# Dividing the subtraction of logarithms between VectorE and GpSimd in the count stage of a graph network

## The chip, the cores and the metric

The kernel runs on one core of a Trainium2 chip. The metric is device time in microseconds of one execution of the whole program, input to output. The kernel before was run three times: 5163.15 us in the median, 5148.55 to 5177.3.

## The reference

The program computes two rounds of a network over 3125 nodes with 256 features and 100000 directed edges: graph attention plus a token mixer, then a mixture of experts, each added to the features. The graph attentions (one in the first round, three in the second) all use the same edges plus a self-loop on every node:

```
src, dst = concat(edge_src, 0..N-1), concat(edge_dst, 0..N-1)
e     = leaky_relu(al_s[src] + al_d[dst], 0.2)
ee    = exp(e - segment_max(e, dst)[dst])
alpha = ee / (segment_sum(ee, dst)[dst] + 1e-16)
out   = segment_sum(h[src] * alpha, dst)
```

The kernel does not gather along edges. It forms for every pair (destination, source) how many edges join them, a 3125 x 3125 matrix of counts, and attends densely: a pair with count n gets the weight n exp(e), a pair without an edge none. The exponent therefore needs the negative logarithm of the count, and a huge number (1e30) where the count is zero. That matrix of "lowered" values is written to HBM once and read again by every attention.

## The kernel before, in words

The stage that is changed is `stage_counts` (line 304). It works through T = 25 tiles. A tile is 125 partitions times 25 lists (the code calls them windows) of R = 125 numbers, so 3125 numbers a partition in float32, 1.56 MB.

For each tile t:

- VectorE (lines 322 to 331) makes four arrays of ones and zeros by comparing the edges' keys with the numbers 0 to 124 (line 327; two input tensors in SBUF, bf16, 3250 elements a partition). They are doubly buffered; before tile t it waits until TensorE has finished tile t-2 (`full`).
- TensorE (lines 333 to 346) multiplies them, list by list, into seven PSUM banks: the products are the counts. It waits for `hot` (the four arrays) and for each bank to be `free`.
- ScalarE (lines 348 to 363) reads each bank twice: line 360 writes the logarithm of the count into `ln`, line 361 writes 1e30 or 0 into `nl` (relu of 1e30 - 1e30 x count). Seven banks make 14 instructions. Then a drain signals `both_ready`. Both arrays hold two tiles, and before tile t ScalarE waits until the store of tile t-2, which used the same half, has landed (`nl_out`).
- VectorE (line 320, `lowered`) subtracts `ln` from `nl` in place, the whole tile in one instruction, and signals `nl_ready`. In VectorE's program this stands behind the four comparisons of tile t+1: the order is comparisons of t+1, subtraction of t, comparisons of t+2, and so on.
- SP (lines 364 to 370) waits for `nl_ready` and stores the tile to HBM in two DMAs (`tile_dma`, lines 65 and 66: 112 partitions, then 13).

GpSimd has no work in this stage. The order on each engine is the order of the code; nothing is scheduled by a planner. The stage ends when all stores have landed, and a barrier over all engines follows. Then a general version of the stage stands in the program, which is skipped for these inputs, and then the first statistics (line 501).

Elsewhere in the program, GpSimd does the last steps on a tile's rows in the attention stages: in the first, line 1118 adds a row tile to X, in the others line 1112 adds two arrays, while VectorE runs two-input instructions over 3125 elements (lines 978 and 983), with a drain behind each.

Of the kernel before, what the change touches and what calls it, by code (L numbers as in the profile page):

```python
# [5 lines left out]
ALU = mybir.AluOpType  # L6
# [9 lines left out]
T = N // R  # L16
# [46 lines left out]
def tile_dma(eng, dst, src, sem):  # L63

    eng.dma_start(dst[0:CUT], src[0:CUT]).then_inc(sem, 16)
    eng.dma_start(dst[CUT:R], src[CUT:R]).then_inc(sem, 16)
# [235 lines left out]

def stage_counts(nc, m, K, own, ownw, steps):

    with Stage(nc, "counts") as s:
        ohb, ohq = s.sb("ohb", [P, 2, 2, PAIRS, R, 2], BF16), s.sb("ohq", [P, 2, 2, PAIRS, QW, 2], BF16)
        nl, ln = s.sb("nl", [R, 2, T, R]), s.sb("ln", [R, 2, T, R])
        ps = s.ps("ps", 7)
        neg = s.sb("neg", [R, 2])
        hot, full, free, both_ready, nl_ready = s.sem("hot"), s.sem("full"), s.sem("free"), s.sem("both_ready"), s.sem("nl_ready")  # L310
        nl_out = [s.sem(f"nl_out{n}") for n in range(2)]
        block = s.block()

        @block.vector
        def _(dve):
            numbers = steps.unsqueeze(1).to_broadcast([P, PAIRS, R, 2])

            def lowered(t):
                dve.wait_ge(both_ready, t + 1)
                nc.vector.tensor_tensor(nl[:, t % 2], nl[:, t % 2], ln[:, t % 2], ALU.subtract).then_inc(nl_ready, 1)  # L320
            for t in range(T):
                if t > 1:
                    dve.wait_ge(full, (t - 1) * 7)
                for c in range(2):
                    for oh, c0 in ((ohq, 0), (ohb, 2)):
                        code = K[:, c0 + c, t, :].rearrange("p (x y) -> p x y", y=2).unsqueeze(2).to_broadcast([P, PAIRS, R, 2])
                        last = nc.vector.tensor_tensor(oh[:, t % 2, c], code, numbers, ALU.is_equal)
                last.then_inc(hot, 1)
                if t > 0:
                    lowered(t - 1)  # L330
            lowered(T - 1)

        @block.tensor
        def _(pe):
            for t in range(T):
                pe.wait_ge(hot, t + 1)
                for j, windows in JOBS:
                    w0, nw = windows[0], len(windows)
                    if t > 0:
                        pe.wait_ge(free, (t - 1) * 7 + j + 1)  # L340
                    nc.tensor.matmul(ps[0:R, j, 0:nw * R], own[:, t, :], ownw[:, w0:w0 + nw, :].rearrange("p w b -> p (w b)"), start=True, stop=False)
                    for x, w in enumerate(windows):
                        for c in range(2):
                            last = nc.tensor.matmul(ps[0:R, j, x * R:(x + 1) * R], ohq[:, t % 2, c, w // 2, :, w % 2], ohb[:, t % 2, c, w // 2, :, w % 2],
                                                    start=False, stop=(x == nw - 1 and c == 1))
                    last.then_inc(full, 1)

        @block.scalar
        def _(act):
            nc.scalar.activation(neg[:, 0:1], m.ones[0:R, 0:1], ACT.Copy, scale=NEG)  # L350
            nc.scalar.activation(neg[:, 1:2], m.ones[0:R, 0:1], ACT.Copy, scale=TINY)
            nc.scalar.drain()
            for t in range(T):
                if t > 1:
                    act.wait_ge(nl_out[t % 2], (t // 2) * 32)
                for j, windows in JOBS:
                    act.wait_ge(full, t * 7 + j + 1)
                    w0, nw = windows[0], len(windows)
                    counted = ps[0:R, j, 0:nw * R].rearrange("p (w b) -> p w b", b=R)
                    nc.scalar.activation(ln[:, t % 2, w0:w0 + nw, :], counted, ACT.Ln, bias=neg[:, 1:2])  # L360
                    nc.scalar.activation(nl[:, t % 2, w0:w0 + nw, :], counted, ACT.Relu, bias=neg[:, 0:1], scale=-NEG).then_inc(free, 1)
                nc.scalar.drain().then_inc(both_ready, 1)

        @block.sync
        def _(sp):
            for t in range(T):
                sp.wait_ge(nl_ready, t + 1)
                tile_dma(sp, m.NLQ[:, t], nl[:, t % 2], nl_out[t % 2])
            for n, x in enumerate(nl_out):
                sp.wait_ge(x, 32 * len(range(n, T, 2)))  # L370
# [2150 lines left out]
def build(nc, a, out):  # L2521
# [12 lines left out]
    with ExitStack() as ctx:  # L2534
# [19 lines left out]
        with ExitStack() as cx:  # L2554
# [13 lines left out]
            with ExitStack() as c:  # L2568
                K, steps = sb("K", [P, 4, T, TE], BF16, c)[:], sb("steps", [P, R, 2], BF16, c)[:]
                own, ownw = sb("own", [P, T, R], BF16, c)[:], sb("ownw", [P, T, R], BF16, c)[:]  # L2570
                stage_keys(nc, m, K, own, ownw, steps, X, x_rows, x_in)
                stage_counts(nc, m, K, own, ownw, steps)
# [116 lines left out]
```

## Time and profile before

| what | us |
|---|---|
| median of three runs | 5163.15 (5148.55 to 5177.3) |
| the profiled execution | 5160.48 |
| its span, first to last instruction | 5158.8 |
| busy: TensorE / VectorE / ScalarE / GpSimd | 4545.8 / 3174.7 / 2848.2 / 1417.0 |
| subtraction at line 320, 25 times | 85.4 busy, 33.6 idle ahead of it |

PE stands for TensorE, PEld for its loading of weights, DVE for VectorE, ACT for ScalarE, POOL for GpSimd, SP for the engine that issues most DMAs; a q behind a name is the engine's queue of instructions. An arrow `<-` in brackets names what ended the idle time just before an instruction. In a tensor operation `125x3125 f32` is partitions by elements a partition.

### The profile page before, as it was taken

The numbers are of one execution on the slowest core, as the hardware profiler recorded it, in microseconds if no ns is written. First come the engines' busy times: TensorE is split into PE (matmuls) and PEld (weight loads), VectorE is DVE, ScalarE is ACT, GpSimd is POOL, SyncE is SP. The second block draws the span as 40 slices with busy tenths as digits, with TensorE's granted clock in tenths as the row PEclk, the third lists the DMA queues.
The fourth block names the chain that finished last, engine by engine and source line by source line (L and its number), as shares of the span: only waits on it lengthen the run. The fifth ranks groups of instructions, "written<-read, shape, count | busy, mean of one in ns | idle before, by whom it ended". The sixth has DMA issues, their size and how long they took to land. (4 is left out here: it accounts for less than half of the span.)

```text
span 5158.8 us, 91254 instructions
## 1 busy us (share of the span) xinstructions
PE 4545.8 (88%) x34042; PEld 4131.4 (80%) x34042; DVE 3174.7 (62%) x2705; ACT 2848.2 (55%) x3889; POOL 1417.0 (27%) x1134
## 2 busy tenths in 40 slices
PE   3555668999999769987799999989999999799989
PEld 3443457999999769964599999978999999688755
DVE  6884322888788531126388888844888888255323
ACT  2662223777777433323077787753778777344332
POOL 0001000122122012210136656640666666100000
PEclk9776779999999789988899999999999999899989
DMA  3881011333333155540144344422443443454100
GB/s 93 137 135 20 3 44 26 97 98 98 86 96 94 56 175 185 184 135 11 39 114 103 101 102 106 103 68 76 105 106 93 106 106 94 118 135 111 29 17 20
DMA packets 199348, 467.51 MB, mean 91 GB/s; under 512 B 108564, under 2 KB 145951, under 8 KB 177016
## 3 DMA queue, kind: packets, MB, share of 16 engines
q1 hardware_dynamic: 179120, 428.36, 32.9%
q0 software_dynamic: 14016, 28.15, 2.2%
q10 hardware_dynamic: 5879, 6.17, 0.4%
q8 instruction: 258, 4.23, 0.4%
q14 instruction: 75, 0.61, 0.0%
HBM read 389.74 MB, written 72.83 MB: 90 GB/s over the span
## 5 line engine op out<-in xcount | busy, mean ns | idle before, releaser
L1161 PE MATMUL g2a_pso<-HX,g2a_wt 125*125 125x129 f32 x5000 | 603.4, 274 | 8.2 <-ACT g2a_wt L1045 4.4
L1161 PE MATMUL g1a_pso<-HX,g1a_wt 125*125 125x129 f32 x5000 | 602.7, 274 | 4.4 <-ACT g1a_wt L1045 3.3
L1161 PE MATMUL g0a_pso<-HX,g0a_wt 125*125 125x65 f32 x5000 | 593.5, 273 | 4.7 <-ACT g0a_wt L1045 3.3
L1161 PEld LDWEIGHTS g0a_pso<-HX,g0a_wt 125*125 125x125 f32 x5000 | 583.6, 193 | 5.0 <-ACT g0a_wt L1045 3.5
L1161 PEld LDWEIGHTS g2a_pso<-HX,g2a_wt 125*125 125x125 f32 x5000 | 576.8, 189 | 8.9 <-ACT g2a_wt L1045 4.8
L1161 PEld LDWEIGHTS g1a_pso<-HX,g1a_wt 125*125 125x125 f32 x5000 | 576.4, 189 | 4.9 <-ACT g1a_wt L1045 3.5
L1045 ACT ACTIVATE g0a_wt<-g0a_pst 125x1000 f32<-125x1000 f32 (+1 forms) x300 | 312.0, 1040 | 197.9 <-PE g0a_pst L1148 197.9
L978 DVE SCALAR_TENSOR_TENSOR g0a_x<-g0a_als,g0a_cd,HX 125x3125 f32<-125x3125 f32 x100 | 347.5, 3475 | 108.5 <-PE g0a_pst L1148 99.3
L978 DVE SCALAR_TENSOR_TENSOR g2a_x<-g2a_als,g2a_cd,g2a_as 125x3125 f32<-125x3125 f32 x100 | 357.7, 3577 | 83.2 <-PE g2a_pst L1148 73.2
L978 DVE SCALAR_TENSOR_TENSOR g1a_x<-g1a_als,g1a_cd,g1a_as 125x3125 f32<-125x3125 f32 x100 | 358.3, 3583 | 81.1 <-PE g1a_pst L1148 70.6
L1045 ACT ACTIVATE g1a_wt<-g1a_pst 125x1000 f32<-125x1000 f32 (+1 forms) x300 | 312.2, 1041 | 169.2 <-PE g1a_pst L1148 169.2
L1045 ACT ACTIVATE g2a_wt<-g2a_pst 125x1000 f32<-125x1000 f32 (+1 forms) x300 | 312.1, 1040 | 168.2 <-PE g2a_pst L1148 168.2
L983 DVE CUSTOM_DVE_ANT_0 g1a_x<-g1a_x,g1a_nl 125x3125 f32<-125x3125 f32 x100 | 344.7, 3447 | 19.6 <-issue 13.9
L983 DVE CUSTOM_DVE_ANT_0 g2a_x<-g2a_x,g2a_nl 125x3125 f32<-125x3125 f32 x100 | 344.0, 3440 | 20.3 <-issue 14.6
L983 DVE CUSTOM_DVE_ANT_0 g0a_x<-g0a_x,g0a_nl 125x3125 f32<-125x3125 f32 x100 | 341.5, 3415 | 20.4 <-issue 14.6
L1148 PE MATMUL g0a_pst<-C,g0a_x 125*125 125x125 f32 x2500 | 346.9, 284 | 3.6 <-ACT g0a_x L1037 3.6
L1037 ACT ACTIVATE g2a_x<-g2a_x,g2a_top 125x1000 f32<-125x1000 f32 (+1 forms) x300 | 346.5, 1156 | 3.8 <-DVEq L985 3.8
L1037 ACT ACTIVATE g0a_x<-g0a_x,g0a_top 125x1000 f32<-125x1000 f32 (+1 forms) x300 | 346.5, 1156 | 1.6 <-DVEq L985 1.6
L1037 ACT ACTIVATE g1a_x<-g1a_x,g1a_top 125x1000 f32<-125x1000 f32 (+1 forms) x300 | 346.5, 1156 | 1.5 <-DVEq L985 1.5
L1148 PE MATMUL g1a_pst<-C,g1a_x 125*125 125x125 f32 x2500 | 322.9, 273 | 3.6 <-ACT g1a_x L1037 3.6
L1148 PE MATMUL g2a_pst<-C,g2a_x 125*125 125x125 f32 x2500 | 322.3, 273 | 2.2 <-ACT g2a_x L1037 2.2
L1148 PEld LDWEIGHTS g0a_pst<-C,g0a_x 125*125 125x125 f32 x2500 | 306.4, 194 | 3.8 <-ACT g0a_x L1037 3.8
(463 smaller groups left out, 8141.9 us busy)
## 6 DMA issues: line engine op xcount, KB each, us to landing
g0a_nl<-lowered SPq DMA_DIRECT2D x50, 1367.2 KB
g1a_nl<-lowered SPq DMA_DIRECT2D x50, 1367.2 KB
g2a_nl<-lowered SPq DMA_DIRECT2D x50, 1367.2 KB
moe_wa<-in_L_ffn_W SPq DMA_DIRECT2D x56, 1024.0 KB, 4.9
lowered<-counts_nl SPq DMA_DIRECT2D x25, 1367.2 KB
g3a_nl<-lowered SPq DMA_DIRECT2D x25, 1367.2 KB
g0a_nl<-lowered SPq DMA_DIRECT2D x50, 158.7 KB
g1a_nl<-lowered SPq DMA_DIRECT2D x50, 158.7 KB
```

The costliest lines, as they stand in the source:

```text
L978: nc.vector.scalar_tensor_tensor(out=x[:, b, :], in0=als[:, h, :], scalar=cd[:, h:h + 1, ds(t, 1)].rearrange("p a b -> p (a b)"), in1=as2[ ...
L983: nc.vector.tensor_tensor_reduce(out=x[:, b, :], in0=x[:, b, :], in1=nl[:, (q + k // HG) % 2, :], scale=1.0, scalar=3e38, op0=ALU.add, op1 ...
L1037: nc.scalar.activation(x[:, b, c0:c1], x[:, b, c0:c1], ACT.Exp, bias=top[:, b:b + 1], scale=-1.0).then_inc(exped, 1)
L1045: nc.scalar.activation(wt[:, side, 0:n * R].rearrange("p (b n) -> p b n", b=banks), pst[0:R, 3 * side:3 * side + banks, 0:per * R], ACT.Co ...
L1148: last = nc.tensor.transpose(pst[0:R, 3 * side + j // per, col:col + R], x[:, ring(q, k), (a0 + j) * R:(a0 + j + 1) * R], m.ident[0:R, 0:R])
L1161: last = nc.tensor.matmul(pso[0:R, unit(q, 0, k) % 2, 0:F + 1], wt[:, side, j * R:(j + 1) * R], HX[:, a, q * HG + k % HG, :], start=(a == ...
```

## The change

The tile's 25 lists are divided: VectorE subtracts lists 0 to 18 (`MINE = 19`), 2375 elements a partition, and GpSimd lists 19 to 24, 750 elements a partition. GpSimd's instruction waits for the same semaphore, `both_ready`, and signals a new one, `rest_ready`. SP waits for both before it stores the tile.

```
+    MINE = 19
...
+        rest_ready = s.sem("rest_ready")
...
             def lowered(t):
                 dve.wait_ge(both_ready, t + 1)
-                nc.vector.tensor_tensor(nl[:, t % 2], nl[:, t % 2], ln[:, t % 2], ALU.subtract).then_inc(nl_ready, 1)
+                nc.vector.tensor_tensor(nl[:, t % 2, 0:MINE], nl[:, t % 2, 0:MINE], ln[:, t % 2, 0:MINE], ALU.subtract).then_inc(nl_ready, 1)
...
+        @block.gpsimd
+        def _(pool):
+            for t in range(T):
+                pool.wait_ge(both_ready, t + 1)
+                nc.gpsimd.tensor_tensor(nl[:, t % 2, MINE:T], nl[:, t % 2, MINE:T], ln[:, t % 2, MINE:T], ALU.subtract).then_inc(rest_ready, 1)
...
             for t in range(T):
                 sp.wait_ge(nl_ready, t + 1)
+                sp.wait_ge(rest_ready, t + 1)
                 tile_dma(sp, m.NLQ[:, t], nl[:, t % 2], nl_out[t % 2])
```

In the orders below a semaphore carries the name under which its number was first taken, in the stage that ran before: `codes_hot` is `both_ready` here, `codes_coded` is `full`. Line numbers after the change are two higher at line 320 and 327 (322 and 329).

GpSimd's program around the stage before: from the gather of the keys through four barriers straight to the norm.

```order
L234 DMA keys_win<-edge_copies,keys_at 125x256 x4
L57 UNCONDITIONAL_BRANCH
L59 ISA [waits barrier_Pool_Activation_PE_DVE_SP_gather] x4
L606 UNCONDITIONAL_BRANCH [waits barrier_Pool_Activation_PE_DVE_SP_gather]
L609 UNCONDITIONAL_BRANCH
```

The same place now:

```order
L57 UNCONDITIONAL_BRANCH
L59 ISA [waits barrier_Pool_Activation_PE_DVE_SP_gather]
L335 UNCONDITIONAL_BRANCH [waits barrier_Pool_Activation_PE_DVE_SP_gather]
L339 ISA
L339 TENSOR_TENSOR counts_nl<-counts_nl,counts_ln 125x750 [waits codes_hot] x25
L57 UNCONDITIONAL_BRANCH
L59 ISA [waits barrier_Pool_Activation_PE_DVE_SP_gather] x3
```

Between the first barrier and the other three GpSimd now has 25 subtractions, each behind ScalarE's drain of its tile; no other work of GpSimd is passed.

VectorE's program for one tile before, from the subtraction of tile 0 to that of tile 1:

```order
L320 TENSOR_TENSOR counts_nl<-counts_nl,counts_ln 125x3125 [waits codes_hot]
L327 TENSOR_TENSOR counts_ohq<-K,steps 128x3250 [waits codes_coded]
L327 TENSOR_TENSOR counts_ohb<-K,steps 128x3250
L327 TENSOR_TENSOR counts_ohq<-K,steps 128x3250
L327 TENSOR_TENSOR counts_ohb<-K,steps 128x3250
L320 TENSOR_TENSOR counts_nl<-counts_nl,counts_ln 125x3125 [waits codes_hot]
```

The same place now:

```order
L322 TENSOR_TENSOR counts_nl<-counts_nl,counts_ln 125x2375 [waits codes_hot]
L329 TENSOR_TENSOR counts_ohq<-K,steps 128x3250 [waits codes_coded]
L329 TENSOR_TENSOR counts_ohb<-K,steps 128x3250
L329 TENSOR_TENSOR counts_ohq<-K,steps 128x3250
L329 TENSOR_TENSOR counts_ohb<-K,steps 128x3250
L322 TENSOR_TENSOR counts_nl<-counts_nl,counts_ln 125x2375 [waits codes_hot]
```

Nothing moves on VectorE: the subtraction is shorter, and the four comparisons of the tile after next stand behind it as before, without a drain between.

## Rows read from the trace of the kernel before

**Rows 1.** Busy us of each engine by stretch; the counts stage, its steady part.

```profile
core 0: us, PE busy (x) PEld busy (x) DVE busy (x) ACT busy (x) POOL busy (x), PEclk, DMA share, GB/s
200.00:300.00 100.00, 57.97 (x495) 48.98 (x493) 92.29 (x44) 63.69 (x120) 0.00 (x0) 0.73 0.86 136
...
90.00:410.00 320.00, 161.14 (x1432) 136.51 (x1430) 269.99 (x152) 190.09 (x356) 0.00 (x0) 0.74 0.78 123
```

**Rows 2.** Timeline (start, duration, instruction, idle before): GpSimd's first work.

```profile
413.88 0.42 POOL L613 COPY XN<-nm_xn 125x256 f32 x1 [337.21 <-DVE nm_xn L572]
```

**Rows 3.** Waits in 90 to 410 us: total us, times, longest.

```profile
ACT counts_ln L360 <- DMA lowered<-counts_nl: 93.1, 22, 7.3
DVE counts_nl L320 <- ACTq L362: 33.6, 22, 9.1
...
SPq L65 <- DVE counts_nl L320: 183.3, 25, 20.1
```

**Rows 4.** Timeline: tile 9's buffer, one turn.

```profile
203.37 0.68 ACT L360 ACTIVATE counts_ln<-counts_ps,counts_neg 125x500 f32<-125x500 f32 x1 [3.39 <-PE counts_ps L344]
...
210.35 0.45 ACT L361 ACTIVATE counts_nl<-counts_ps,counts_neg 125x125 f32<-125x125 f32 x1
...
210.87 3.41 DVE L320 TENSOR_TENSOR counts_nl<-counts_nl,counts_ln 125x3125 f32<-125x3125 f32 x1 [0.37 <-ACTq L362]
...
214.20 1.84 DVE L327 TENSOR_TENSOR counts_ohq<-K,steps 128x3250 bf16<-128x3250 bf16 x1
214.31 0.32 SPq L65 DMA_DIRECT2D lowered<-counts_nl  x1
...
219.49 1.84 DVE L327 TENSOR_TENSOR counts_ohb<-K,steps 128x3250 bf16<-128x3250 bf16 x1
...
226.65 0.68 ACT L360 ACTIVATE counts_ln<-counts_ps,counts_neg 125x500 f32<-125x500 f32 x1 [3.62 <-DMA lowered<-counts_nl]
```

**Rows 5.** Timeline: ScalarE's first instruction of tiles 2 and 24.

```profile
123.30 0.68 ACT L360 ACTIVATE counts_ln<-counts_ps,counts_neg 125x500 f32<-125x500 f32 x1 [7.28 <-DMA lowered<-counts_nl]
...
376.08 0.68 ACT L360 ACTIVATE counts_ln<-counts_ps,counts_neg 125x500 f32<-125x500 f32 x1 [5.24 <-DMA lowered<-counts_nl]
```

**Rows 6.** DMA in 190 to 240 us: busy tenths in 40 slices; packets.

```profile
DMA  2499999961049999997089999991009999997019
...
DMA packets 13479, 6.73 MB, mean 135 GB/s; under 512 B 13475, under 2 KB 13475, under 8 KB 13475
```

**Rows 7.** Instructions on `nl`: duration ns min/median/max, first and last start.

```profile
L320 DVE TENSOR_TENSOR counts_nl<-counts_nl,counts_ln x25: 3408/3416/3417, 108.5 to 383.6; 125x3125 f32<-125x3125 f32 x25
```

**Rows 8.** Timeline: a small two-input VectorE instruction.

```profile
410.40 0.20 DVE L508 TENSOR_TENSOR st_half<-st_st 125x25 f32<-125x25 f32 x1
```

**Rows 9.** GpSimd's additions in the attention stages, by line, as rows 7.

```profile
L1118 POOL TENSOR_TENSOR X<-X,g0a_y x50: 452/3399/3623, 940.3 to 1744.4; 125x128 f32 x46, 125x128 f32<-125x128 f32 x4
...
L1112 POOL TENSOR_TENSOR g1a_y<-g1a_y,g1a_low x50: 721/727/3821, 2649.3 to 3440.2; 125x256 f32<-125x256 f32 x50
```

**Rows 10.** Timeline, first attention stage: VectorE and GpSimd side by side.

```profile
997.38 3.48 DVE L978 SCALAR_TENSOR_TENSOR g0a_x<-g0a_als,g0a_cd,HX 125x3125 f32<-125x3125 f32 x1 [1.06 <-PE g0a_pst L1148]
1000.97 3.42 DVE L983 CUSTOM_DVE_ANT_0 g0a_x<-g0a_x,g0a_nl 125x3125 f32<-125x3125 f32 x1
...
1005.70 3.47 DVE L978 SCALAR_TENSOR_TENSOR g0a_x<-g0a_als,g0a_cd,HX 125x3125 f32<-125x3125 f32 x1 [1.03 <-PE g0a_pst L1148]
1009.56 3.41 DVE L983 CUSTOM_DVE_ANT_0 g0a_x<-g0a_x,g0a_nl 125x3125 f32<-125x3125 f32 x1 [0.39 <-issue]
...
1005.86 3.62 POOL L1118 TENSOR_TENSOR X<-X,g0a_y 125x128 f32 x1 [0.24 <-issue]
```

## The prediction

> **What bounds the kernel now.** I read the busy times by stretch first, to see how large the touched stage is: the counts stage lies in 90 to 410 us, some 6% of a span of 5158.8 us, and in the steady part of it VectorE is busy 92.29 of 100 us, ScalarE 63.69, TensorE 57.97, GpSimd 0, and the DMA engines 0.86 of the time [rows 1]. A change here can move the whole time by a few tens of us at most unless it breaks something. GpSimd does nothing in the whole stage: at 413.88 us it starts its first instruction after a gap of 337 us, so the new work meets no old work on its own engine [rows 2].
>
> The share says VectorE, but the waits say otherwise. ScalarE waits 93.1 us in 22 places for a store of `lowered` to land, VectorE waits 33.6 us in 22 places for ScalarE's drain before its subtraction, and the store's queue waits for the subtraction all 25 times [rows 3]. That is a ring over one of the two buffers of `nl`: ScalarE fills it, VectorE subtracts, SP stores, and ScalarE may fill it again two tiles on. Tile 9 shows one turn [rows 4]: ScalarE from 203.37 to 210.35 + 0.45 = 210.80 (7.43 us), VectorE's subtraction from 210.87 for 3.41 us (0.07 us after ScalarE), the store at 214.31 (0.03 us after), and ScalarE on the same buffer at 226.65, 12.34 us later, released by the landing. Together 23.28 us for two tiles. From tile 2 (123.30) to tile 24 (376.08) eleven such turns take 252.78 us, 22.98 us each or 11.49 us a tile [rows 5]. The two buffers turn half a period apart.
>
> Two other resources lie close beneath. The stores keep the DMA engines busy 0.86 x 11.49 = 9.9 us of each 11.49, and the strip of DMA activity shows an idle gap in every tile [rows 1, 6]: the stores don't bound, but a shorter ring would meet them at 9.9 us. VectorE's four comparisons run from 214.20 to 219.49 + 1.84 = 221.33, 7.13 us, and with the subtraction 10.54 us of 11.49 [rows 4]. Each comparison begins before the one ahead has ended, and the first begins at 214.20 where the subtraction ends at 214.28.
>
> **The change part by part.** VectorE's subtraction shrinks from 25 to 19 lists, 3125 to 2375 elements a partition. The 3125 take 3.416 us [rows 7] and 25 elements of the same operation 0.20 us [rows 8], so an element costs (3.416 - 0.20) / 3100 = 1.037 ns and 2375 take 0.20 + 2350 x 1.037 ns = 2.64 us: 0.78 us less, 25 times.
>
> GpSimd's subtraction is new: 750 elements, two inputs in SBUF, 25 times. Nearest rows: the same kind of operation takes 0.452 us at best on 128 elements and 0.727 us (median) on 256 [rows 9], 2.15 ns an element, so 0.727 + 494 x 2.15 ns = 1.79 us. Pure proportion to the 256 would make it 2.13 us.
>
> Both wait for the same drain of ScalarE, and SP now waits for both. If the two ran side by side, GpSimd's 1.79 us would hide beneath VectorE's 2.64 us, the step from drain to store would shrink from 3.42 to 2.64 us, and the ring by 0.78 us. The lower bound is this.
>
> The rows say that they don't run side by side. In the first attention stage GpSimd's addition of 128 elements, 0.452 us at best, has a median of 3.399 us [rows 9]. One instance shows why [rows 10]: VectorE starts a two-input instruction at 1005.70 and ends it at 1009.17; GpSimd starts at 1005.86 and ends at 1009.48, 0.31 us after VectorE. VectorE's next instruction starts at 1009.56, 0.39 us after the one before it, where undisturbed the same pair is 0.11 us apart (997.38 + 3.48 = 1000.86 to 1000.97). So GpSimd stood still under VectorE's instruction, then VectorE stood still under GpSimd's.
>
> The page SBUF — State Buffer of the Trainium skill, section "Who interferes with whom", states this as a rule: a VectorE instruction with two SBUF inputs and a GpSimd instruction that reads SBUF exclude each other for the whole instruction. The durations just quoted agree. By the rule the split of the subtraction is a sequence and costs time; without it the split saves 0.78 us a turn.
>
> I therefore take the two one after the other. VectorE first: 2.64 us, then what is left of GpSimd's. In the row above 0.31 us were left of 0.452, so 0.14 us are spent ahead: 1.79 - 0.14 = 1.65 us, together 4.29 us. GpSimd first: 1.79 us, a handover of 0.08 us (1009.48 to 1009.56), 2.64 us: 4.51 us. Against 3.42 us the step grows by 0.87 to 1.09 us; with GpSimd at 2.13 us by up to 1.43.
>
> How often it counts: the ring of the even tiles holds from tile 0 to the end of the stage, since tile 24's store is the last thing in it; 13 steps (tiles 0, 2, ... 24) lie on that path. Sum: 13 x 0.87 to 13 x 1.09 = +11 to +14 us, up to +19 with the dear GpSimd; a tile then takes (22.98 + 1.0) / 2 = 12.0 us. VectorE's own turn becomes 7.13 + 2.64 + 1.65 to 1.79 of standing still = 11.4 to 11.6 us, still under 12.0, so it is not the next bound, but its idle time falls to about half a microsecond a tile. The extra wait on SP stands ahead of the two halves of one store and of nothing else before the next tile's wait; the landing itself is unchanged. The extra semaphore and GpSimd's 25 waits cost nothing, because the engine is idle. TensorE waits for the comparisons, has 42 us of each 100 free, and follows.
>
> The profiled execution took 5160.48 us; with +13 it becomes 5173.5. The median of the three runs is 2.67 us above it, so against that it is 5176. I say 5175.
>
> **The rivals.**
>
> *Side by side.* The lock does not bite here and the step is 2.64 us: 13 x 0.78 = 10 us off, 5150 us from the profiled time, 5153 from the median. For it: nothing but the small size of the work. Against it: the median of 3.399 us [rows 9]. Below 11.1 us a tile the stores' 9.9 us do not bind yet.
>
> *GpSimd is left standing.* Between the subtraction and the next comparison VectorE makes no pause [rows 4], whereas in the attention stages a drain of about 0.1 us parts its instructions, and there GpSimd got in. If VectorE's next comparison, which also has two inputs in SBUF, comes ahead of the waiting GpSimd, the store waits for it too. Behind one comparison (7.13 / 4 = 1.78 us) the step is 2.64 + 1.78 + 1.65 = 6.07 us, +2.65 x 13 = +34 us: 5195 from the profiled time, 5198 from the median. Behind all four the step is 2.64 + 7.13 + 1.65 = 11.42 us, +8.0 on 12 turns (the last tile has no comparison behind it) and +0.87: +97 us, 5258 or 5260. From one comparison on it is slower by more than the bound below. For it: the overlapping starts of VectorE's instructions; against it: wherever GpSimd waited in this trace it got in after a single VectorE instruction (its longest waits, 3.623 us, are one instruction of 3.47 and its own rest), and if it starts first it can't be left standing.
>
> The same section of that page says that the order of issue decides who blocks; both instructions here are released by one event, so the page leaves open which is first. No row of before shows these two released together.
>
> **How the numbers follow.** One after the other 0.68, side by side 0.10, behind one comparison 0.10, behind all four 0.12. A measurement of this kernel tells 0.5% (26 us) from no change, hardly less: three runs spread over 29 us. The first case is then "same" by 0.94 of its share, with 0.05 of it above the bound by scatter and a dearer GpSimd; side by side is "same" by 0.8 of its share and "faster" by 0.2; behind one comparison is "slower" by 0.6, behind four always. Slower: 0.03 + 0.06 + 0.12 = 0.21. Faster: 0.02 + 0.01 of scatter in the first case, with a little for what I don't see: 0.04. Same: 0.75. The range from 5150 to 5206 takes in the first three cases and leaves out the fourth; the likeliest case alone is 5165 to 5190.
>
> **What would show it.** Right: GpSimd's subtraction or VectorE's stretched by the other (one of the pair ends 4.2 to 4.6 us after ScalarE's drain), stores 12.0 us apart, ScalarE's wait for the landing longer by half a microsecond a tile, VectorE's first comparison pushed back by GpSimd. Wrong in size: GpSimd's undisturbed instruction far from 1.79 us. Side by side: SP released by VectorE every time, 2.7 us after the drain, stores 11.1 us apart. Left standing: GpSimd ending in the middle or at the end of the comparisons, 6 to 11 us after the drain, stores 12.8 to 15.5 us apart. Anything that moves outside 90 to 410 us would contradict the whole reading.

## The result and the profile after

The changed kernel took 5175.95 us in the median (5160.59 to 5188.51, 19 runs), the kernel before, run with it, 5163.28 us (5148.55 to 5177.44, 19 runs): a ratio of 1.0028, 95% interval 1.0016 to 1.0041, or 12.7 us more (by the interval 8 to 21). The forecast was 5175.

The profile after, timeline of tiles 8 and 9 (start, duration, engine, instruction, idle before it):

```profile
204.60 0.46 ACT L369 ACTIVATE counts_nl<-counts_ps,counts_neg 125x125 f32<-125x125 f32 x1
...
205.13 2.63 DVE L322 TENSOR_TENSOR counts_nl<-counts_nl,counts_ln 125x2375 f32<-125x2375 f32 x1 [1.82 <-ACTq L370]
...
205.17 4.23 POOL L339 TENSOR_TENSOR counts_nl<-counts_nl,counts_ln 125x750 f32<-125x750 f32 x1 [11.40 <-ACTq L370]
...
207.68 3.43 DVE L329 TENSOR_TENSOR counts_ohq<-K,steps 128x3250 bf16<-128x3250 bf16 x1
...
209.48 0.32 SPq L65 DMA_DIRECT2D lowered<-counts_nl  x1
...
214.56 1.84 DVE L329 TENSOR_TENSOR counts_ohb<-K,steps 128x3250 bf16<-128x3250 bf16 x1
...
215.84 2.18 POOL L339 TENSOR_TENSOR counts_nl<-counts_nl,counts_ln 125x750 f32<-125x750 f32 x1 [6.43 <-ACTq L370]
...
216.32 4.20 DVE L322 TENSOR_TENSOR counts_nl<-counts_nl,counts_ln 125x2375 f32<-125x2375 f32 x1
...
220.54 0.32 SPq L65 DMA_DIRECT2D lowered<-counts_nl  x1
```

This is [rows 4] after the change. In tile 8 ScalarE ends at 204.60 + 0.46 = 205.06. VectorE and GpSimd are released together. VectorE goes first, undisturbed, to 207.76; GpSimd is not done until 209.40, 1.64 us later, and VectorE's next comparison takes 3.43 us where it takes 1.84 elsewhere. The store goes out 4.42 us after ScalarE's end; in [rows 4] it was 3.51. In tile 9 the last comparison of VectorE still runs (to 216.40) when both are released. GpSimd waits beneath it, gets in ahead of VectorE's subtraction and ends at 218.02; that subtraction, begun at 216.32, takes 4.20 us.

Durations of the two in all 25 tiles (ns, min/median/max):

```profile
L322 DVE TENSOR_TENSOR counts_nl<-counts_nl,counts_ln x25: 2620/2633/4204, 108.6 to 394.6; 125x2375 f32<-125x2375 f32 x25
L339 POOL TENSOR_TENSOR counts_nl<-counts_nl,counts_ln x25: 1764/4218/4232, 108.6 to 394.7; 125x750 f32<-125x750 f32 x25
```

GpSimd's least, 1.764 us, is its own time; its median holds 2.45 us of standing still. The waits of the stage, as [rows 3]:

```profile
ACT counts_ln L368 <- DMA lowered<-counts_nl: 104.2, 22, 9.0
DVE counts_nl L322 <- ACTq L370: 27.3, 13, 9.5
...
SPq L376 <- POOL counts_nl L339: 169.9, 25, 20.8
...
SPq L65 <- DVE counts_nl L322: 25.6, 9, 6.0
```

ScalarE waits 11 us longer for landings than in [rows 3]. SP's last wait is for GpSimd in 16 tiles, as in tile 8, and for VectorE in the 9 where GpSimd got in first, as in tile 9. The landing itself did not change: on the buffer of the even tiles ScalarE starts again 11.98 us after the store's issue in the mean, before and after. The first instruction of tiles 2 and 24, and the first work of the next stage:

```profile
125.11 0.68 ACT L368 ACTIVATE counts_ln<-counts_ps,counts_neg 125x500 f32<-125x500 f32 x1 [9.04 <-DMA lowered<-counts_nl]
...
387.13 0.68 ACT L368 ACTIVATE counts_ln<-counts_ps,counts_neg 125x500 f32<-125x500 f32 x1 [4.65 <-DMA lowered<-counts_nl]
...
414.19 0.75 DVE L510 BATCH_NORM_STATS2 st_st<-X 125x6 f32<-125x256 f32 x2 [16.91 <-PEq L60]
```

A tile takes (387.13 - 125.11) / 22 = 11.91 us, from [rows 5] it took 11.49. The next stage of the kernel before began here:

```profile
401.93 0.43 DVE L501 BATCH_NORM_STATS2 st_st<-X 125x6 f32<-125x256 f32 x1 [14.94 <-PEq L60]
```

So the stage costs 12.3 us more, as much as the medians differ by. The profiled execution after (span 5186.8) is 28 us longer than the one before; the other 16 us lie in later stages, which the change does not touch. That execution is the longest of the 19 runs (5188.51 us), and single runs spread over 28 to 29 us for either kernel; the medians differ by hardly more than the stage does. What made it long outside the stage no run shows.

### The profile page after: what moved, and what is told of

Read it like the earlier page. It is cut to its first block and busy times, and to the rows that moved or that the text cites. A ratio compares the mean times of both kernels' runs of the same rounds, so it can differ in the third digit from the quotient of the medians.

```text
span 5186.8 us, 91306 instructions
## 1 busy us (share of the span) xinstructions
PE 4561.4 (88%) x34042; PEld 4144.2 (80%) x34042; DVE 3190.8 (62%) x2705; ACT 2851.0 (55%) x3889; POOL 1503.3 (29%) x1159
```

## The experiments

The theory: a VectorE instruction with two inputs in SBUF and a GpSimd instruction that reads shut each other out, so the divided subtraction is a sequence, and the ring of buffer, subtraction and store passes the loss on. The rivals: GpSimd is slow for another reason (any work at its side, a start-up); the two still overlap in part; the stores are the limit and not the ring.

**One input instead of two.** In the changed kernel:

```
-                nc.vector.tensor_tensor(nl[:, t % 2, 0:MINE], nl[:, t % 2, 0:MINE], ln[:, t % 2, 0:MINE], ALU.subtract).then_inc(nl_ready, 1)
+                nc.vector.tensor_reduce(red[:, t % 2, 0:MINE], nl[:, t % 2, 0:MINE], AX_X, ALU.add).then_inc(nl_ready, 1)
```

> VectorE's subtraction of lists 0 to 18 is replaced by a sum over the same 2375 elements of one array into a small tile (those lists are then not lowered); GpSimd's subtraction stays. Theory (two VectorE inputs in SBUF against a reading GpSimd): VectorE takes about 2.6 us, GpSimd runs beside it undisturbed in 1.76 us, the store is issued 2.7 us after ScalarE's drain instead of 4.41, tiles 11.1 us apart, time about 10 us under the kernel before (5153). Rival (GpSimd is slowed by any VectorE work at its side, or by waking up beside it): GpSimd still 4.2 us, store 4.4 us after the drain, time as with the change, 5176.

Durations (as above), then tile 9 in the timeline:

```profile
L323 DVE TENSOR_REDUCE counts_red<-counts_nl x25: 2614/2627/2628, 108.6 to 361.6; 125x19 f32<-125x2375 f32 x25
L340 POOL TENSOR_TENSOR counts_nl<-counts_nl,counts_ln x25: 1767/1777/2041, 108.6 to 361.7; 125x750 f32<-125x750 f32 x25
```

```profile
203.70 2.63 DVE L323 TENSOR_REDUCE counts_red<-counts_nl 125x19 f32<-125x2375 f32 x1 [1.04 <-ACTq L371]
203.75 1.78 POOL L340 TENSOR_TENSOR counts_nl<-counts_nl,counts_ln 125x750 f32<-125x750 f32 x1 [8.92 <-ACTq L371]
...
206.35 0.32 SPq L65 DMA_DIRECT2D lowered<-counts_nl  x1
```

VectorE is busy for the same 2.63 us beside it, yet GpSimd's instruction, unchanged, falls from 4.218 to 1.777 us, and the store follows VectorE's end at once. The rival falls: it is not that VectorE is active.

This edit takes away two things, the second input and nearly all of VectorE's writing (19 sums instead of 2375 numbers), so VectorE's writing could be what shuts GpSimd out. The trace of the kernel before speaks against that: later in the program VectorE adds a tile in PSUM to one in SBUF (one input in SBUF, 256 elements written), while GpSimd copies from SBUF to SBUF.

```profile
2498.50 0.42 DVE L2351 TENSOR_TENSOR X<-X,lo_ps 125x256 f32 x1 [0.44 <-PE lo_ps L704]
2498.51 0.40 POOL L687 COPY lo_xs<-XT 128x250 f32 x1 [0.47 <-PE lo_ps L704]
```

```profile
L2351 DVE TENSOR_TENSOR X<-X,lo_ps x25: 420/421/422, 2493.4 to 2516.7; 125x256 f32 x25
L687 POOL COPY lo_xs<-XT x25: 387/395/397, 2491.6 to 2512.2; 128x250 f32 x25
```

Neither is stretched in any of its 25 executions, though most overlap like these two. A GpSimd instruction with one input is held up like the others where VectorE has two inputs in SBUF (line 1106: 0.389 us at least, 3.154 in the median). So what is left is the second input in SBUF.

The whole time does not decide it: 5140.77 us (12 runs) against 5139.64 (the kernel before, 17 runs in the same set; the next three experiments are measured against it too), ratio 0.9989 (0.9972 to 1.0007), in which the expected 10 us less and no change both fit.

**A GpSimd instruction that only writes.** `MINE = 13`, and

```
-                nc.gpsimd.tensor_tensor(nl[:, t % 2, MINE:T], nl[:, t % 2, MINE:T], ln[:, t % 2, MINE:T], ALU.subtract).then_inc(rest_ready, 1)
+                nc.gpsimd.memset(nl[:, t % 2, MINE:T], 0.0).then_inc(rest_ready, 1)
```

> Lists 0 to 12 stay with VectorE (1.86 us); GpSimd fills lists 13 to 24 with zeros in place of subtracting (1500 elements written, none read, about 1.34 us by the memsets of the kernel before; those lists are then wrong). Theory (only a GpSimd instruction that reads is shut out): both side by side, store 2.0 us after ScalarE's drain, tiles 10.7 us apart, time about 20 us under the kernel before (5143). Rival (any GpSimd instruction is shut out): one after the other, store 3.1 to 3.3 us after the drain, time about 5160.

```profile
L322 DVE TENSOR_TENSOR counts_nl<-counts_nl,counts_ln x25: 1847/1853/1854, 108.8 to 352.7; 125x1625 f32<-125x1625 f32 x25
L339 POOL MEMSET counts_nl<- x25: 1348/1349/1355, 108.8 to 352.7; 125x1500 f32 x25
```

Those are the durations, and tile 9 in the timeline:

```profile
200.01 1.85 DVE L322 TENSOR_TENSOR counts_nl<-counts_nl,counts_ln 125x1625 f32<-125x1625 f32 x1 [0.77 <-ACTq L370]
200.03 1.35 POOL L339 MEMSET counts_nl<- 125x1500 f32 x1 [8.31 <-ACTq L370]
```

Neither varies by more than 7 ns, though both start at the same event: they run side by side, so in these runs only what GpSimd reads meets VectorE. The store goes out 1.95 us after the drain (2.0 were expected). One run took 5131.45 us against 5139.64, 8 us less where 20 were expected; a single run can't settle that size.

**More lists for GpSimd.** `MINE = 13`, nothing else.

> GpSimd gets 12 lists instead of 6 (1500 elements), VectorE 13. Theory (the times add): VectorE 1.86 us, GpSimd alone 3.34 us, together the store 5.1 to 5.3 us after the drain, a list moved costs about 0.13 us, tiles 12.3 to 12.5 us apart, time 10 to 14 us over the change (5187 to 5190). Rival 1 (a fixed cost of the meeting, GpSimd otherwise beside): store 3.6 to 4.0 us after the drain, time about 5165 to 5170. Rival 2 (side by side): store 3.45 us after the drain, time 5163.

Timeline of tile 0:

```profile
109.20 1.85 DVE L322 TENSOR_TENSOR counts_nl<-counts_nl,counts_ln 125x1625 f32<-125x1625 f32 x1 [2.48 <-ACTq L370]
...
109.25 5.01 POOL L339 TENSOR_TENSOR counts_nl<-counts_nl,counts_ln 125x1500 f32<-125x1500 f32 x1 [32.77 <-ACTq L370]
...
110.97 5.00 DVE L329 TENSOR_TENSOR counts_ohq<-K,steps 128x3250 bf16<-128x3250 bf16 x1
...
114.35 0.33 SPq L65 DMA_DIRECT2D lowered<-counts_nl  x1
```

VectorE 1.85 us, then 3.21 us of GpSimd after it; the store goes out 5.2 us after the drain (ScalarE ends at 109.13), and the comparison behind is stretched to 5.00 us. Only tiles 0, 2 and 24 look like this. In the others GpSimd starts first, as in tile 20:

```profile
348.79 0.46 ACT L369 ACTIVATE counts_nl<-counts_ps,counts_neg 125x125 f32<-125x125 f32 x1
...
349.36 3.40 POOL L339 TENSOR_TENSOR counts_nl<-counts_nl,counts_ln 125x1500 f32<-125x1500 f32 x1 [8.57 <-ACTq L370]
349.47 5.01 DVE L322 TENSOR_TENSOR counts_nl<-counts_nl,counts_ln 125x1625 f32<-125x1625 f32 x1
...
354.50 0.32 SPq L65 DMA_DIRECT2D lowered<-counts_nl  x1
```

Here GpSimd takes 3.40 us and VectorE's subtraction is stretched from 1.85 to 5.01; the store goes out 5.25 us after the drain. In either order the times add, as the theory has it, and both rivals (3.45 to 4.0 us) fall. The tiles' distance was missed: 11.98 us instead of 12.3 to 12.5. The stretched subtraction makes VectorE's own turn the bound (from tile 3 to tile 23 it does not wait for ScalarE at all), and the step from drain to store is up to 6.3 us from tile 3 on, where VectorE comes late. The one run took 5178.01 us, 38 us over its own kernel before (23 to 27 were expected: 10 to 14 over the change and the change's 13); a single run can't settle a difference of that size.

**In turn by the program.** VectorE's subtraction waits for `rest_ready` in place of `both_ready`:

```
-                dve.wait_ge(both_ready, t + 1)
+                dve.wait_ge(rest_ready, t + 1)
```

> VectorE's subtraction waits for GpSimd's, so the two are one after the other by the program. Theory: they are so already; GpSimd alone takes 1.76 us and ends 1.9 us after the drain, VectorE 2.63 us more, store 4.6 us after the drain against 4.41, 13 x 0.2 = 3 us more than with the change at most (5178), VectorE's next comparison no longer stretched. Rival (the two still overlap in part, with the change): the step grows by clearly more than 0.2 us, up to 1.7 us, time up to 5198.

Timeline of tile 10, in which ScalarE ends at 223.42 + 0.45 = 223.87:

```profile
223.42 0.45 ACT L369 ACTIVATE counts_nl<-counts_ps,counts_neg 125x125 f32<-125x125 f32 x1
...
223.99 1.77 POOL L339 TENSOR_TENSOR counts_nl<-counts_nl,counts_ln 125x750 f32<-125x750 f32 x1 [9.75 <-ACTq L370]
225.79 2.63 DVE L322 TENSOR_TENSOR counts_nl<-counts_nl,counts_ln 125x2375 f32<-125x2375 f32 x1 [1.84 <-POOL counts_nl L339]
...
228.45 0.32 SPq L65 DMA_DIRECT2D lowered<-counts_nl  x1
```

A step made a sequence by a semaphore takes 4.58 us, the "parallel" one 4.42. So what the parallel one overlaps is 0.16 us, and the rival falls. The one run took 5166.18 us, 26.5 over its kernel before, where the change's 13 and 3 more, some 16, were expected. The step is not always 4.58 us: in some tiles GpSimd waits beneath a comparison first (5.88 us in tile 6), and tiles are 11.54 us apart. Whether that or the scatter of a single run makes the 10 us is not shown.

**Before, after, and VectorE earlier.** Three kernels on one chip. The third is the kernel before with

```
             def lowered(t):
+                dve.wait_ge(free, t * 7 + 4)
+                nc.vector.tensor_tensor(nl[:, t % 2, 0:16], nl[:, t % 2, 0:16], ln[:, t % 2, 0:16], ALU.subtract)
                 dve.wait_ge(both_ready, t + 1)
-                nc.vector.tensor_tensor(nl[:, t % 2], nl[:, t % 2], ln[:, t % 2], ALU.subtract).then_inc(nl_ready, 1)
+                nc.vector.tensor_tensor(nl[:, t % 2, 16:T], nl[:, t % 2, 16:T], ln[:, t % 2, 16:T], ALU.subtract).then_inc(nl_ready, 1)
```

> The kernel before, once more, for a trace beside the other kernels of this set. Every theory: the subtraction ends 3.5 us after ScalarE's drain; the tiles' distance follows from the landing time of the stores on this chip, (7.43 + 3.51 + landing) / 2: 11.5 us at 12.0, 10.9 us at 10.85.

> The change, once more. Theory (GpSimd and VectorE one after the other): store 4.41 us after the drain on an undisturbed tile, 0.9 us later than before; tiles 0.45 us further apart as long as VectorE's own turn of 11.5 us is not longer than the ring; where the stores land in 10.85 us the ring is 11.35 us, VectorE's turn of 11.5 us takes over and the cost grows to 0.6 us a tile. Time 11 to 17 us over before (ratio 1.002 to 1.0035). Rival (the difference of the first timing was between chips or sets of runs): no difference or a gain.

> GpSimd does nothing again; VectorE subtracts lists 0 to 15 as soon as ScalarE has read four of the seven banks (2.26 us) and lists 16 to 24 after the drain (1.34 us). Theory (the ring sets the pace, and only what stands between drain and store counts): store 1.4 us after the drain where VectorE is free, ring 10.4 us a tile or less, so VectorE's own turn of 7.13 + 2.26 + 1.34 = 10.7 us sets the pace: tiles 10.7 to 10.9 us apart, 15 to 20 us less than before where before has 11.5 us a tile, 3 to 8 us less where it has 10.9. Rival (the stores are at their limit): landing time grows by what the step loses, no gain.

Before: 5142.58 us in the median of 23 runs; the execution that was profiled took 5126.32. The change: 5154.36 (12 runs), ratio 1.0021 (1.0004 to 1.0037). The earlier part: 5123.15 (12 runs), ratio 0.9963 (0.9949 to 0.9977). In the timelines of the three, in this order, ScalarE's first instruction of tiles 2 and 24 and the first work of the next stage:

```profile
122.07 0.68 ACT L360 ACTIVATE counts_ln<-counts_ps,counts_neg 125x500 f32<-125x500 f32 x1 [6.67 <-DMA lowered<-counts_nl]
...
359.28 0.68 ACT L360 ACTIVATE counts_ln<-counts_ps,counts_neg 125x500 f32<-125x500 f32 x1 [4.18 <-DMA lowered<-counts_nl]
...
383.68 0.43 DVE L501 BATCH_NORM_STATS2 st_st<-X 125x6 f32<-125x256 f32 x1 [13.47 <-PEq L60]
```

```profile
122.81 0.68 ACT L368 ACTIVATE counts_ln<-counts_ps,counts_neg 125x500 f32<-125x500 f32 x1 [7.89 <-DMA lowered<-counts_nl]
...
370.24 0.68 ACT L368 ACTIVATE counts_ln<-counts_ps,counts_neg 125x500 f32<-125x500 f32 x1 [4.19 <-DMA lowered<-counts_nl]
...
395.98 0.43 DVE L510 BATCH_NORM_STATS2 st_st<-X 125x6 f32<-125x256 f32 x1 [15.61 <-PEq L60]
```

```profile
119.96 0.68 ACT L362 ACTIVATE counts_ln<-counts_ps,counts_neg 125x500 f32<-125x500 f32 x1 [4.66 <-DMA lowered<-counts_nl]
...
349.29 0.68 ACT L362 ACTIVATE counts_ln<-counts_ps,counts_neg 125x500 f32<-125x500 f32 x1 [3.10 <-DMA lowered<-counts_nl]
...
371.66 0.43 DVE L503 BATCH_NORM_STATS2 st_st<-X 125x6 f32<-125x256 f32 x1 [13.54 <-PEq L60]
```

Tiles are 10.78, 11.25 and 10.42 us apart; the next stage begins 12.3 us later with the change, 12.0 us earlier with the early part. The change costs the same here although a turn of the ring is shorter than in [rows 5] (2 x 10.78 = 21.56 us instead of 22.98, the stores landing about 1.4 us sooner).

With the change VectorE has almost no idle time left there: in 140 to 340 us it is busy 199.30 of 200 us, where it was busy 188.48 in the first profile of the change (columns as [rows 1]):

```profile
140.00:340.00 200.00, 117.94 (x1026) 99.89 (x1026) 199.30 (x89) 130.57 (x247) 58.77 (x18) 0.76 0.76 139
```

The early part shows what the ring pays for: work taken out from between drain and store, with VectorE doing all of it. Its pace is then VectorE's own turn, in which nothing waits any more:

```profile
203.01 1.84 DVE L329 TENSOR_TENSOR counts_ohq<-K,steps 128x3250 bf16<-128x3250 bf16 x1
...
210.06 2.23 DVE L320 TENSOR_TENSOR counts_nl<-counts_nl,counts_ln 125x2000 f32<-125x2000 f32 x1
212.21 1.32 DVE L322 TENSOR_TENSOR counts_nl<-counts_nl,counts_ln 125x1125 f32<-125x1125 f32 x1
213.45 1.84 DVE L329 TENSOR_TENSOR counts_ohq<-K,steps 128x3250 bf16<-128x3250 bf16 x1
```

From one first comparison to the next 213.45 - 203.01 = 10.44 us. I had put it at 10.7 to 10.9 by adding durations; they overlap by some 0.08 us at each joint, which is one reason why the gain came out larger than the 3 to 8 us expected. The medians differ by 19 us, the stage by 12 in the profiled executions; where the other 7 come from I can't say, and the interval reaches down to 12. A single execution does not tell them: outside the stage the profiled ones scatter by as much as the stage differs (spans 5124.6 before and 5124.0 with the early part). The rival (stores at their limit) falls: tiles are 0.36 us closer together, and the landings did not grow (10.60 us before and 10.52 with the early part, mean of the even tiles from the store's issue to ScalarE's next start). This version is faster than both kernels, by 0.4% of the kernel before.

## Why the prediction was right, point by point

- *The ring bounds the stage.* Shown: 0.91 us more between drain and store gave 0.42 us a tile in the first pair (two buffers, so half), and with less between them the tiles came 0.36 us closer together, until VectorE's own turn set the pace.
- *One after the other.* Shown by one input instead of two, by the memset and, for VectorE's writing, by line 2351 beside line 687. The page SBUF — State Buffer of the Trainium skill, section "Who interferes with whom", makes the reading GpSimd instruction and the second SBUF input its conditions, and excepts a GpSimd instruction that only writes; 4.218 against 1.777 us, and 1.349 us beside VectorE, agree on both.
- *Sizes.* VectorE's part 2.64 us foreseen, 2.633 measured; GpSimd alone 1.79 foreseen, 1.764 measured; the step 4.29 us if VectorE is first, 4.42 measured, because GpSimd had 1.64 us left and SP and the release take some 0.1 us, most of which the 3.42 that I compared with had left out too. The difference, 0.91 us, lies within 0.87 to 1.09. With GpSimd first 4.51 us were foreseen; tile 17, where it starts 0.05 us ahead of VectorE, took 4.40, so that order is no dearer and the upper end of the range, 13 x 1.09, was too high.
- *The sum.* 13 steps gave +11 to +14 us; the stage gave +12.3, the medians +12.7. A tile was to take 12.0 us and took 11.91. That 5175 lies 1 us from the measured median is luck beside that: the step alone left 3 us open, and single runs spread over 28. The prediction named anything that moves outside 90 to 410 us as a sign against it; the 16 us of the two profiled executions are such a move, which the medians do not show and whose cause stays open.
- *VectorE's own turn.* Foreseen at 11.4 to 11.6 us, under the ring. Where the stores landed sooner the tiles are 11.25 us apart, and the four comparisons (4 x 1.76) with a stretched subtraction of 4.20 make 11.24, a little less than I had put it, since I added durations that overlap. The ring is there as long (7.43 for ScalarE, 4.41 from drain to store, 10.65 to ScalarE's next start: 22.49 us for two tiles), so both bind at once.
- *The rivals.* Side by side fell: in every one of the 25 tiles GpSimd's subtraction or a two-input instruction of VectorE, or both, is stretched or held up. Left standing fell too: without a drain between VectorE's instructions GpSimd still got in behind one of them, ahead of a comparison in tile 8 and ahead of the subtraction in tile 9. That VectorE's instructions start before the last has ended, which spoke for it, did not keep GpSimd out. What spoke against it, that GpSimd got in after a single VectorE instruction wherever it waited, held; I called 3.623 us its longest wait, though [rows 9] has one of 3.821, which is still less than one VectorE instruction of 3.47 and GpSimd's own 0.72.

## What to carry to other kernels

Before a part of an instruction goes to GpSimd, look in the trace for a GpSimd instruction of the same kind beside a two-input VectorE instruction, and compare its least duration with its median: here a median of several times the least was standing still, not work, and the two durations added. Price the step where it stands in its ring, and count the turns of one buffer, not the tiles. Here the division cost 12 us a run; leaving the work on VectorE, and beginning part of it as soon as part of its input was there, saved 12 us in the stage.

## What the runs showed that I had not expected

- A waiting GpSimd got in after a single VectorE instruction even where VectorE's instructions follow one another without a pause; the next VectorE instruction then began on time in the profile and was stretched (1.84 to 3.43 us, 2.63 to 4.20 us). Both engines looked busy for the whole of it: GpSimd's 86 us of busy time in the stage hold about 44 us of work (25 x 1.764).
- A GpSimd memset of 1500 elements ran beside a two-input VectorE instruction without a trace of delay (1.348 to 1.355 us).
- The same stores landed about 1.4 us sooner in a later set of runs, for a reason that no run shows. With the change that left VectorE next to no idle time, while the cost of the change stayed at 12 us.
